# A mixture-of-experts kernel: down products issued three halves behind the gates instead of two, one buffer more for h and for its parts, and two more halves split

## The chip, the cores and the metric

The kernel runs on the 8 cores of one Trainium2 chip. Each core takes 8 of the 64 sequences (256 tokens) and all of the weights, and no core waits for another. The time is the device time, in microseconds (us), of the slowest of the eight cores. A profile of one execution on the slowest core shows each instruction of each engine: TensorE (PE; PEld is its weight load), VectorE (DVE), ScalarE (ACT), GpSimd (POOL), and SyncE (SP), whose queue issues the loads.

## The reference

`x` has 64 sequences of 32 tokens of 128 features, in float32. A first layer picks an adapter by the sequence's language and normalises; a second layer is a mixture of eight experts and one shared expert, all of which are computed for every token:

```python
x = x + _L0_cond_ref(...)            # adapter by language, layer norm, gamma and beta by language
# _L1_cond_ref, h = x:
g = jnp.einsum('bsd,edf->ebsf', h, Wg)
u = jnp.einsum('bsd,edf->ebsf', h, Wu)
expert_outs = jnp.einsum('ebsf,efd->ebsd', jax.nn.silu(g) * u, Wd)      # D = 128, F = 512
expert_output = jnp.einsum('be,ebsd->bsd', gating_probs, expert_outs)
shared = jnp.einsum('bsf,fd->bsd', jax.nn.silu(h @ Sg) * (h @ Su), Sd)
x = x + (1.0 - sg) * expert_output + sg * shared
```

## The kernel before

Features lie on the partitions and the core's 256 tokens along the free dimension. After the first layer (about the first 12 us of the profile) the nine experts are worked through as 18 **halves**, g = 0 to 17, two to an expert: a half is 256 of the expert's 512 hidden features, as two blocks of 128, so one half fills a PSUM bank of 128x512 for the gate and one for the up product. The gating factor of a sequence is multiplied into the input of the up product (`xs`).

**PE's order, written by hand.** For each g from 2 on, one *slot*: `gate(g)`, `up(g)`, then `down_of(g - LAG)`; after the last slot the down products that are left follow one after the other. All 18 down products add into one bank, `down_ps`. A product in full float32 is one `matmul` (L531, L550, and L576 for a down product); the profile shows two records for each. A **split** product takes a high part and a rest of both operands (type fp32r) and adds three products, high x high, rest x high, high x rest (helper `three`, L522 to L524). Gates and ups of all experts but the first are split. A down product is split only for the halves in the list `SPLIT`; the others go in full float32 straight from `h` and the loaded weights. In `SPLIT` before are 4, 5, 6, 8, 9, 10 and 12 to 16: of the halves from 4 on, 7, 11 and the last, 17, are missing.

**What feeds it.** Each engine runs its own queue in program order, and semaphores tie them together. For half g in slot g:

- ACT: `silu_of(g)` (L277, needs the gate; also the product of half g - 3); `h_high(g-1)` (L299, the high part of h) where half g - 1 is split; in odd slots `down_high` (L292, high part of the next expert's down weights), in even ones `input_high` (L287); up to slot 13 `weight_high` (L283, gate or up weights of two experts ahead).
- DVE: `product_of(g)` (L394, h = up x silu, one input in PSUM); `h_low(g-1)` (L413, the rest of h, both inputs in SBUF); in even slots `down_low` (L407); up to slot 13 `weight_low` (L390).
- POOL: in even slots `xs` (L254) for three experts ahead, in odd ones `xs_lo` (L258), both of SBUF alone, released by the silu and up of the slot.
- PE waits in `gate(g)` for the product of half g - 3, which frees the PSUM banks (there are NP = 3 of each), and for the weights' parts; in `down_of(g)` for `h_low(g)`, if it is split.

**Buffers.** `h` has NH = 4 buffers and `product_of(g)` waits for down product g - NH. `h_hi` and `h_lo` have NS = 2, and `h_high` of the n-th split half waits for the down product of the split half NS places before. `down_high` and `down_low` take all 512 columns of an expert's weights if its second half is in `SPLIT`, else 256:

```python
def split_cols(e):
    return slice(0, F) if HALVES * e + 1 in SPLIT else slice(0, F // HALVES)
...
up(g)
if g >= LAG:
    down_of(g - LAG)
```

SP issues every load in one row at the start, in the order of use; each weight tensor has its own place in SBUF, so no load waits for a buffer.

Of the kernel before, what the change touches and what calls it, by code (L numbers as in the profile page):

```python
# [19 lines left out]
def adapter_moe(nc, small, w2, tables, gate_up, down, outT):  # L20
# [23 lines left out]
    assert D == P and TT * P == N and B * S == N and CHUNK * 4 <= 2048 and HALVES == 2  # L44
    assert TAIL == 64 and B * E >= P - TAIL and TAIL + L <= P

    NP, NH, NW = 3, 4, 5
    LAG = 2
    WARM, FILL = 16, 3

    SPLIT = [4, 5, 6, 8, 9, 10, 12, 13, 14, 15, 16]
    SPLIT_DOWN = sorted({g // HALVES for g in SPLIT})
    NS = 2

    ctx = ExitStack()
    with ctx:
        def sb(name, shape, dt=F32):
            return ctx.enter_context(nc.sbuf_tensor(name, shape, dt))
# [48 lines left out]
        dn_lo = sb("dn_lo", [P, len(SPLIT_DOWN), F], F32R)  # L107
        h_hi = sb("h_hi", [P, NS, CHUNK], F32R)
        h_lo = sb("h_lo", [P, NS, CHUNK], F32R)
        result = sb("result", [P, N])  # L110
# [79 lines left out]
        def split_half(g):  # L190

            return SPLIT.index(g) if g in SPLIT else None

        def split_cols(e):

            return slice(0, F) if HALVES * e + 1 in SPLIT else slice(0, F // HALVES)

# [64 lines left out]
        def _(act):  # L262
# [31 lines left out]
            def h_high(g):  # L294
                n = split_half(g)
                act.wait_ge(s_h, g + 1)
                if n >= NS:
                    act.wait_ge(s_down, SPLIT[n - NS] + 1)
                nc.scalar.activation(h_hi[:, n % NS, :], h[:, g % NH, :], ACT.Copy).then_inc(s_hhi, 1)  # L299

# [31 lines left out]
        def _(dve):  # L332
# [77 lines left out]
            def h_low(g):  # L410
                n = split_half(g)
                dve.wait_ge(s_hhi, n + 1)
                nc.vector.tensor_tensor(h_lo[:, n % NS, :], h[:, g % NH, :], h_hi[:, n % NS, :].bitcast(F32),  # L413
                                        ALU.subtract).then_inc(s_hlo, 1)
# [33 lines left out]
        def _(pe):  # L448
# [95 lines left out]
            def up(g):  # L544
                e, half = divmod(g, HALVES)
                for k in range(PAIR):
                    f = slice((half * PAIR + k) * P, (half * PAIR + k + 1) * P)
                    ps = up_bank(g, k)[:, k * N:(k + 1) * N]
                    if e == 0:
                        mm = nc.tensor.matmul(ps, gu_raw[:, e, 1, f], xs[:, e, :], start=True, stop=True)  # L550
                    else:
                        mm = three(ps, gu_hi[:, e % NW, 1, f], gu_lo[:, e % NW, 1, f], xs_hi[:, e, :], xs_lo[:, e, :])
                    if k == PAIR - 1 or g == G - 1:
                        mm.then_inc(s_up, 1)

            def down_of(g):
                e, half = divmod(g, HALVES)
                n = split_half(g)
                if n is not None:
                    place = SPLIT_DOWN.index(e)  # L560
                    pe.wait_ge(s_dlo, place + 1)
                    pe.wait_ge(s_hlo, n + 1)
                    for k in range(PAIR):
                        d = slice((half * PAIR + k) * P, (half * PAIR + k + 1) * P)
                        cols = slice(k * N, (k + 1) * N)
                        mm = three(down_ps[:, 0:N], dn_hi[:, place, d], dn_lo[:, place, d],
                                   h_hi[:, n % NS, cols], h_lo[:, n % NS, cols], first=False, last=False)
                    mm.then_inc(s_down, 1)
                    return
                if half == 0:  # L570
                    pe.wait_ge(s_dn[e], 16)
                for k in range(PAIR):
                    if k == 0 or g == G - 1:
                        pe.wait_ge(s_h, g + 1 + k)
                    d = slice((half * PAIR + k) * P, (half * PAIR + k + 1) * P)
                    mm = nc.tensor.matmul(down_ps[:, 0:N], dn_raw[:, e, d], h[:, g % NH, k * N:(k + 1) * N],  # L576
                                          start=g == 0 and k == 0, stop=g == G - 1 and k == PAIR - 1)
                mm.then_inc(s_down, 1)
# [8 lines left out]
            for g in range(2, G):  # L587
# [14 lines left out]
# [3 lines that stand above are left out]
            for g in range(G - LAG, G):  # L605
                down_of(g)


def build_program(shapes, types, out_shape):
    nc = bass.Bass("TRN2", target_bir_lowering=False)  # L610
    args = [nc.dram_tensor(f"in_{name}", shapes[name], types[name], kind="ExternalInput").ap() for name in INPUTS]
    outT = nc.dram_tensor("outT", out_shape, F32, kind="ExternalOutput").ap()
    adapter_moe(nc, *args, outT)
    return nc
# [43 lines left out]
```

## Time and profile before

| | |
|---|---|
| time, 3 runs | 57.08 us median (57.02 to 57.32) |
| profiled execution | 56.67 us |
| its span on the slowest core (core 3) | 54.8 us (cores: 54.1 to 54.8) |
| busy in the span: PE, DVE, ACT, POOL | 50.6, 40.3, 33.8, 14.7 us |

The span runs from the first to the last instruction of a core; the 1.87 us between span and time lie around it. Busy time is the time in which an engine has at least one instruction at work. The records of PE and DVE overlap a little (a matmul's record lasts 0.28 us and the next begins 0.12 us after it), so the costs below are taken from start to start.

### The profile page before, as it was taken

The page shows a single profiled execution, that of the slowest core. Times are in us where ns is not written, and L with a number is a line of the kernel's source. Part 1 is how long each engine was busy: PE and PEld are TensorE (multiplying, and loading weights), DVE is VectorE, ACT ScalarE, POOL GpSimd, SP SyncE. Part 2 cuts the span into 40 slices and gives each one's busy share as a digit, 9 for nine tenths or more (in the row PEclk, how much of TensorE's full clock was granted, in tenths as well). Part 3 has the DMA queues.
Part 4 walks back from the last instruction along what each step waited for, and adds up shares of the span by engine and source line. Part 5 has one row for each costly group of instructions (what it writes and reads, how often), then busy time and mean ns, then how long its engine had stood idle before and what let it go on. Part 6 is the DMA issues. An engine that isn't in the chain of part 4 may idle for free.

```text
span 54.8 us, 1332 instructions; the slowest of 8 cores (54.1 to 54.8 us)
## 1 busy us (share of the span) xinstructions
PE 50.9 (93%) x370; PEld 47.1 (86%) x370; DVE 40.3 (74%) x77; ACT 33.9 (62%) x69; POOL 14.7 (27%) x28
## 2 busy tenths in 40 slices
PE   1999999999999999999999999999999999999900
PEld 1666799779889999999999999999999999999700
DVE  0205455729999995979799989999998898398330
ACT  0064152249997686397989867989949929564000
POOL 3820002509595260331413405405005000000000
PEclk9999999999999999999999999999999999999999
DMA  0399599997988999999511000000000000000002
GB/s 0 38 306 292 141 293 332 306 353 275 265 226 269 423 338 377 324 344 354 214 72 58 0 0 6 0 0 0 0 0 0 0 0 0 0 12 0 6 0 96
DMA packets 3051, 7.84 MB, mean 143 GB/s; under 512 B 346, under 2 KB 612, under 8 KB 3044
## 3 DMA queue, kind: packets, MB, share of 16 engines
q1 hardware_dynamic: 3024, 7.74, 45.7%
q8 instruction: 3, 0.05, 0.4%
q14 instruction: 4, 0.03, 0.3%
q10 hardware_dynamic: 20, 0.01, 0.1%
HBM read 7.62 MB, written 0.13 MB: 141 GB/s over the span
## 4 chain that ended last, share of the span: by engine, by line
PE 93%; DVE 1%; issue 1%; DVEq 0%
PE down_ps L576 11%; PE gate_ps L453 7%; PE up_ps L522 7%; PE gate_ps L522 7%; PE gate_ps L523 7%; PE gate_ps L524 7%; PE up_ps L524 7%; PE up_ps L523 7%; PE down_ps L522 5%; PE down_ps L524 5%; PE down_ps L523 5%; PE gate_ps L531 3%; PE up_ps L550 3%; PE gate_ps L460 3%; PE up_ps L490 2%; PE gate_ps L490 1%
## 5 line engine op out<-in xcount | busy, mean ns | idle before, releaser
L277 ACT ACTIVATE silu<-gate_ps 128x512 f32<-128x512 f32 x18 | 10.7, 596 | 6.3 <-PE gate_ps L524 6.2
L394 DVE TENSOR_TENSOR h<-up_ps,silu 128x512 f32<-128x512 f32 (+1 forms) x18 | 12.0, 673 | 3.2 <-ACT silu L277 2.8
L390 DVE TENSOR_TENSOR gu_lo<-gu_raw,gu_hi 128x512 fp32r<-128x512 f32 x16 | 11.6, 736 | 0.3
L522 PE MATMUL gate_ps<-x2T_hi,gu_hi 128*128 128x256 f32 x32 | 10.3, 323 | 0.0
L283 ACT ACTIVATE gu_hi<-gu_raw 128x512 fp32r<-128x512 f32 x16 | 9.7, 622 | 0.4 <-DMA gu_raw<-in_gate_up 0.4
L523 PE MATMUL gate_ps<-x2T_hi,gu_lo 128*128 128x256 f32 x32 | 9.0, 280 | 0.0
L524 PE MATMUL gate_ps<-x2T_lo,gu_hi 128*128 128x256 f32 x32 | 8.9, 279 | 0.0
L522 PE MATMUL up_ps<-xs_hi,gu_hi 128*128 128x256 f32 x31 | 8.8, 283 | 0.0
L524 PE MATMUL up_ps<-xs_lo,gu_hi 128*128 128x256 f32 x31 | 8.7, 281 | 0.0
L258 POOL TENSOR_TENSOR xs_lo<-xs,xs_hi 128x256 fp32r<-128x256 f32 x7 | 5.6, 794 | 11.7 <-ACT silu L277 11.7
L523 PE MATMUL up_ps<-xs_hi,gu_lo 128*128 128x256 f32 x31 | 8.7, 280 | 0.0
L413 DVE TENSOR_TENSOR h_lo<-h,h_hi 128x512 fp32r<-128x512 f32 x11 | 8.3, 755 | 0.0
L576 PE MATMUL down_ps<-h,dn_raw 128*128 128x256 f32 x28 | 7.2, 379 | 0.0
L299 ACT ACTIVATE h_hi<-h 128x512 fp32r<-128x512 f32 x11 | 6.9, 624 | 0.5 <-DVE h L394 0.5
L522 PE MATMUL down_ps<-h_hi,dn_hi 128*128 128x256 f32 x22 | 6.3, 285 | 0.0
L523 PEld LDWEIGHTS gate_ps<-x2T_hi,gu_lo 128*128 128x128 f32 x32 | 6.1, 190 | 0.2
L524 PE MATMUL down_ps<-h_lo,dn_hi 128*128 128x256 f32 x22 | 6.2, 283 | 0.0
L522 PEld LDWEIGHTS gate_ps<-x2T_hi,gu_hi 128*128 128x128 f32 x32 | 6.1, 189 | 0.2
L523 PE MATMUL down_ps<-h_hi,dn_lo 128*128 128x256 f32 x22 | 6.2, 282 | 0.0
L254 POOL TENSOR_TENSOR xs<-x2T,coef 128x256 f32<-128x256 f32 x6 | 4.5, 743 | 6.5 <-ACT silu L277 5.2
L524 PEld LDWEIGHTS gate_ps<-x2T_lo,gu_hi 128*128 128x128 f32 x32 | 6.1, 190 | 0.0
L522 PEld LDWEIGHTS up_ps<-xs_hi,gu_hi 128*128 128x128 f32 x31 | 5.8, 188 | 0.1
(95 smaller groups left out, 87.2 us busy)
## 6 DMA issues: line engine op xcount, KB each, us to landing
gu_raw<-in_gate_up SPq DMA_DIRECT2D x9, 512.0 KB, 13.5
dn_raw<-in_down SPq DMA_DIRECT2D x9, 256.0 KB, 15.0
small_in<-in_small SPq DMA_DIRECT2D x1, 329.5 KB, 3.4
w_in<-in_w SPq DMA_DIRECT2D x1, 192.0 KB, 3.5
outT<-result SPq DMA_DIRECT2D x1, 128.0 KB, 1.7
tables_in<-in_tables ACTq DMA_DIRECT2D x1, 10.0 KB
```

The costliest lines, as they stand in the source:

```text
L254: nc.gpsimd.tensor_tensor(by_batch(xs[:, e + 3, :]), by_batch(x2T[:, :]), each_token(coef[:, e + 3, :]), ALU.mult).then_inc(s_xs_pool, 1)
L258: nc.gpsimd.tensor_tensor(xs_lo[:, e + 2, :], xs[:, e + 2, :], xs_hi[:, e + 2, :].bitcast(F32), ALU.subtract).then_inc(s_xslo_pool, 1)
L277: nc.scalar.activation(silu[:, g % NP, :], gate_ps[g % NP][:, :], ACT.Silu).then_inc(s_silu, 1)
L283: nc.scalar.activation(gu_hi[:, e % NW, m, :], gu_raw[:, e, m, :], ACT.Copy).then_inc(s_whi, 1)
L299: nc.scalar.activation(h_hi[:, n % NS, :], h[:, g % NH, :], ACT.Copy).then_inc(s_hhi, 1)
L390: nc.vector.tensor_tensor(gu_lo[:, e % NW, m, :], gu_raw[:, e, m, :], gu_hi[:, e % NW, m, :].bitcast(F32), ALU.subtract).then_inc(s_wlo, 1)
L394: nc.vector.tensor_tensor(h[:, g % NH, cols], up_bank(g, k)[:, cols], silu[:, g % NP, cols], ALU.mult).then_inc(s_h, 1)
L413: nc.vector.tensor_tensor(h_lo[:, n % NS, :], h[:, g % NH, :], h_hi[:, n % NS, :].bitcast(F32), ALU.subtract).then_inc(s_hlo, 1)
L522: nc.tensor.matmul(ps, a_hi, b_hi, start=first, stop=False)
L523: nc.tensor.matmul(ps, a_lo, b_hi, start=False, stop=False)
L524: return nc.tensor.matmul(ps, a_hi, b_lo, start=False, stop=last)
L576: mm = nc.tensor.matmul(down_ps[:, 0:N], dn_raw[:, e, d], h[:, g % NH, k * N:(k + 1) * N], start=g == 0 and k == 0, stop=g == G - 1 and k ...
```

## The change

`LAG` goes from 2 to 3: in slot g, PE issues the down product of half g - 3; slot 2 has none, and three are left after the last slot's instead of two. `h` has five buffers instead of four (`NH`), and the parts of h three instead of two (`NS`). Halves 7 and 11 join `SPLIT`: their down products go as three fp32r products per block, `h_high` and `h_low` run for them, and `down_high` and `down_low` of experts 3 and 5 take 512 columns instead of 256. No other line changes.

```diff
-    NP, NH, NW = 3, 4, 5
-    LAG = 2
+    NP, NH, NW = 3, 5, 5
+    LAG = 3
     WARM, FILL = 16, 3
 
-    SPLIT = [4, 5, 6, 8, 9, 10, 12, 13, 14, 15, 16]
+    SPLIT = [4, 5, 6, 7, 8, 9, 10, 11, 12, 13, 14, 15, 16]
     SPLIT_DOWN = sorted({g // HALVES for g in SPLIT})
-    NS = 2
+    NS = 3
```

## Rows read from the trace of the kernel before

**Rows 1.** The page: PE's busy time, and its granted clock in 40 slices.

```profile
PE 50.6 (92%) x370; PEld 46.9 (85%) x370; DVE 40.3 (73%) x77; ACT 33.8 (62%) x69; POOL 14.7 (27%) x28
...
PEclk9999999999999999999999999999999999999999
```

**Rows 2.** Waits of PE, whole span: all of them.

```profile
PE gate_ps L453 <- PEq L610: 1.1, 1, 1.1
PE gate_ps L460 <- DMA small_in<-in_small: 0.3, 1, 0.3
```

**Rows 3.** Timeline of PE: start, length, engine, line, operation, tiles, forms, count.

```profile
16.88 1.03 PE L576 MATMUL down_ps<-h,dn_raw 128*128 128x256 f32 x4
...
28.96 0.28 PE L523 MATMUL gate_ps<-x2T_hi,gu_lo 128*128 128x256 f32 x1
...
31.08 0.28 PE L523 MATMUL gate_ps<-x2T_hi,gu_lo 128*128 128x256 f32 x1
...
32.36 1.03 PE L576 MATMUL down_ps<-h,dn_raw 128*128 128x256 f32 x4
...
33.34 0.28 PE L523 MATMUL gate_ps<-x2T_hi,gu_lo 128*128 128x256 f32 x1
...
34.64 0.32 PE L522 MATMUL down_ps<-h_hi,dn_hi 128*128 128x256 f32 x1
...
35.52 0.28 PE L523 MATMUL gate_ps<-x2T_hi,gu_lo 128*128 128x256 f32 x1
```

**Rows 4.** Timeline of PE, the second such stretch and the end.

```profile
39.76 0.28 PE L523 MATMUL gate_ps<-x2T_hi,gu_lo 128*128 128x256 f32 x1
...
42.02 0.28 PE L523 MATMUL gate_ps<-x2T_hi,gu_lo 128*128 128x256 f32 x1
...
44.17 0.28 PE L523 MATMUL gate_ps<-x2T_hi,gu_lo 128*128 128x256 f32 x1
...
50.40 0.32 PE L522 MATMUL down_ps<-h_hi,dn_hi 128*128 128x256 f32 x1
...
51.16 1.03 PE L576 MATMUL down_ps<-h,dn_raw 128*128 128x256 f32 x4
```

**Rows 5.** Timeline of DVE; in brackets the idle time before, and its releaser.

```profile
15.88 1.28 DVE L394 TENSOR_TENSOR h<-up_ps,silu 128x512 f32<-128x512 f32 x2
17.08 1.70 DVE L390 TENSOR_TENSOR gu_lo<-gu_raw,gu_hi 128x512 fp32r<-128x512 f32 x2
...
26.38 0.69 DVE L394 TENSOR_TENSOR h<-up_ps,silu 128x512 f32<-128x512 f32 x1 [0.30 <-ACT silu L277]
26.99 0.68 DVE L413 TENSOR_TENSOR h_lo<-h,h_hi 128x512 fp32r<-128x512 f32 x1
27.59 0.42 DVE L407 TENSOR_TENSOR dn_lo<-dn_raw,dn_hi 128x256 fp32r<-128x256 f32 x1
27.93 0.69 DVE L390 TENSOR_TENSOR gu_lo<-gu_raw,gu_hi 128x512 fp32r<-128x512 f32 x1
...
31.23 0.68 DVE L407 TENSOR_TENSOR dn_lo<-dn_raw,dn_hi 128x512 fp32r<-128x512 f32 x1
31.83 0.68 DVE L390 TENSOR_TENSOR gu_lo<-gu_raw,gu_hi 128x512 fp32r<-128x512 f32 x1
...
33.35 1.11 DVE L413 TENSOR_TENSOR h_lo<-h,h_hi 128x512 fp32r<-128x512 f32 x1
...
42.03 0.78 DVE L413 TENSOR_TENSOR h_lo<-h,h_hi 128x512 fp32r<-128x512 f32 x1
```

**Rows 6.** Timeline of ACT, an odd slot: its first two instructions, and the next slot's first.

```profile
36.41 0.60 ACT L277 ACTIVATE silu<-gate_ps 128x512 f32<-128x512 f32 x1 [0.22 <-PE gate_ps L524]
36.91 0.62 ACT L299 ACTIVATE h_hi<-h 128x512 fp32r<-128x512 f32 x1
...
38.53 0.60 ACT L277 ACTIVATE silu<-gate_ps 128x512 f32<-128x512 f32 x1
```

**Rows 7.** Timeline of POOL in slots 9 and 10.

```profile
33.17 0.74 POOL L258 TENSOR_TENSOR xs_lo<-xs,xs_hi 128x256 fp32r<-128x256 f32 x1 [1.90 <-ACT silu L277]
35.05 0.62 POOL L254 TENSOR_TENSOR xs<-x2T,coef 128x256 f32<-128x256 f32 x1 [1.14 <-ACT silu L277]
```

## The prediction, made before the changed kernel was run

> **What bounds the kernel now.** I read the page first: PE is busy in 50.6 of 54.8 us, DVE in 40.3, and the granted clock of PE stands at its full level in every slice [rows 1]. So the question is whether PE's busy time hides waits. The list of PE's waits has two entries, both ahead of the first real product, 1.1 and 0.3 us, and none in the 18 halves [rows 2]. But a record of a matmul lasts 0.28 us and the next starts about 0.12 us later, so a short wait can sit inside a "busy" engine; I therefore read PE's timeline from start to start. There the slots are even. With a split down product a slot takes 2.12 us (28.96 to 31.08); with one in full float32, that of half 7, the slot takes 2.26 (31.08 to 33.34) [rows 3]. In two places a first matmul of a down product lasts 0.32 us instead of 0.28, at 34.64 (half 8) and 50.40 (half 16) [rows 3, 4]: two delays of 0.04 us, the only ones I find from half 3 on. PE sets the end, and what shortens its row of matmuls shortens the time one for one, as long as no other engine comes too late.
>
> **Halves 7 and 11 split: what PE saves.** The slot that holds the unsplit down product and the slot behind it both run longer. Half 7: 33.34 - 31.08 = 2.26, then 35.52 - 33.34 = 2.18, of which 0.04 is the delay at 34.64; together 4.40 without it [rows 3]. Two split slots take 2 x 2.12 = 4.24, so the full float32 costs 0.16. Half 11: 44.17 - 39.76 = 4.41, so 0.17 [rows 4]. The change turns both into split ones: **0.33 us** less on PE.
>
> The Trainium skill (FP8 and Floating Point Precision, section TensorE Precision Notes) says that a true FP32 product takes four passes through the array; two products would then be eight passes against the six of a split half. Priced by passes of 0.12 us that would be an estimate of 0.24 us for a half and 0.47 for both; the slots show 0.16 and 0.17, and the sum goes by the slots.
>
> **LAG 3: what moves on PE.** No down product is added or dropped. Slot 2 loses its own, and one more stands behind the last slot; in all they cost the same. What can change is who waits.
>
> - *At the front* the gate of half 3 can start where the first down product stood, at 16.88 [rows 3], and needs the product of half 0. DVE did the products of halves 0 and 1 from 15.88 in 1.28 us, which is 0.60 and 0.68 from start to start, so the first ended at about 16.56 and the second at 17.16 [rows 5]: 0.3 us in hand. The gate of half 4 then comes at 16.88 + 12 x 0.12 + 0.86 (an unsplit down product: the 0.71 of a split one, six matmuls of 0.12, and the 0.16 above), about 19.1, and needs the second product (17.16) and weight rests that were done by 17.08 + 1.70 = 18.78 [rows 5]. I take nothing. If PE had to wait for the second product as well, it would be 17.16 - 16.88 = 0.28 us: the other end.
> - *In the middle and at the end* the two delays of 0.04 us go. The rest of h of half 8 was done at 33.35 + 1.11 = 34.46 [rows 5] for a down product due at 34.64; with LAG 3 that product stands a slot, 2.12 us, later. The one at 50.40 has two other down products ahead of it instead of one, 0.71 us more. **0.08 us** less. The last down product waits for the last silu and product; it too gets 0.71 us more air, so nothing new ends last.
>
> **More buffers.** The product of half g now waits for the down product of g - 5, which PE issues in slot g - 2, as it did for g - 4 at LAG 2. The high part of h waits for the split half three places before, whose down product stands ahead of the gate that the silu in front of it on ACT waits for anyway. Both waits are past when they are reached: nothing. No load is added or moved, on SP's queue or another.
>
> **What DVE and ACT pay.** DVE gets two rests of h, 0.60 us each from start to start (26.99 to 27.59), and two rests of down weights on 512 columns, 0.60 (31.23 to 31.83), instead of 256, 0.34 (27.59 to 27.93) [rows 5]: 2 x 0.60 + 2 x 0.26 = 1.72 us. An even slot then holds a product (0.61, from 26.38 to 26.99) and three more of 0.60, 2.41 us; an odd one 1.81; a pair 4.22, against 4.24 of PE. DVE is full but not over, up to slot 13; behind it the weight rests are gone, and a pair takes 3.02. On top come instructions drawn out beside POOL: 42.03 took 0.78 and 33.35 took 1.11 instead of 0.68 [rows 5]. How far may DVE fall behind? The tightest half before was 8, with nothing in hand; half 12 was done at 42.03 + 0.78 = 42.81, and its down product began at 44.17 - 0.84 = 43.33 (0.84 is 35.52 - 34.64 without the delay), 0.5 in hand [rows 3 to 5]. LAG 3 adds 2.12 to each. So even if none of the 1.72 us went into DVE's idle time (0.30 us of it ahead of 26.38), the parts would still come 0.4 us before PE asks. Price **0**, by that cover; without it, that is with LAG at 2, what of the 1.72 us finds no idle time would stand on PE's path. Behind a waiting down product on PE the next gate is queued, and for that ACT and DVE would wait. The product itself is less tight: that of half 9 had ended when 33.35 began, and the gate of half 12, which needs its banks, came one slot before 39.76, some 4 us later [rows 4, 5].
>
> ACT gets two high parts of h, at most 0.62 us each [rows 6], and two wider down parts. Its fullest slot before is an odd one with a silu, a high part of h, and down and weight parts on 512 columns: it fits into 38.53 - 36.41 = 2.12 us [rows 6], just a slot of PE. Slots 5 and 9 become such slots, and 8 and 12 get the lighter set of an even slot. Price 0.
>
> **Sum.** 0.33 + 0.08 = 0.41 us off the profiled execution's 56.67: 56.26. The median of the three runs lies 0.41 above that execution; the same gain on it gives 57.08 - 0.41 = **56.67 us**.
>
> **Rivals.**
>
> - *The gain is lost, no change that can be measured.* Either the front costs up to 0.28 us, which gives 56.95, or the parts come late by some tenths in slots 10 to 14. For it: DVE has hardly 0.02 us in hand for a pair of slots, so every drawn out instruction stays until slot 14. Against it: the 2.12 us. It gives 56.8 to 57.2.
> - *DVE falls behind in earnest: slower.* The place is slots 8 to 13, where PE would wait in the down product for the rest of h. A rest of h at 33.35 ended at 34.46, 0.55 us behind the end of POOL's instruction (33.17 + 0.74 = 33.91) [rows 5, 7]: it seems to have stood still until POOL was done. DVE without idle time has such instructions (two inputs in SBUF) at work for most of a slot, so POOL's five in slots 8 to 13 could each hold one up by their whole length: 3 x 0.74 + 2 x 0.62 = 3.46 us [rows 7]. With 1.72 that is 5.2 against the 2.1 to 2.6 in hand: PE would wait some 2.6 to 3.1, and the time would be about 59.5. It decides against the change from 2.1 + 0.41 = 2.5 us of lateness, that is from 0.8 us of such stops. Against it: POOL starts on the same silu as DVE's product, which reads PSUM and which the trace shows undisturbed at its 0.69, and a late DVE holds back POOL as well.
>   The Trainium skill (SBUF — State Buffer, section Who interferes with whom) says that a VectorE instruction with two inputs in SBUF and a GpSimd instruction that reads SBUF shut each other out, the second waiting until the first ends. The 1.11 us of this trace agrees; by that rule the harm depends on who starts first, which is why I leave the chance small.
> - *A split half is worth more than the slots show*, since with no unsplit one left in the middle PE keeps its pace. By two matmuls of 0.12 for a half it would be 0.48 + 0.08: 56.5 us. Against it: both stretches agree on 0.16 and 0.17.
>
> **Chances.** The forecast 0.68, lost gain 0.22, DVE behind 0.06, more than forecast 0.04. A difference of 0.5%, 0.29 us, is about what a measurement of this kernel can tell from none; the forecast is only 0.12 us beyond it, so I leave 0.06 of its 0.68 within. Faster 0.62 + 0.04 = 0.66; within 0.06 + 0.22 + 0.01 = 0.29; slower 0.05. The runs spread over 0.3 us, so the forecast's own range is 56.5 to 56.85; with half of the lost gain it reaches to 57.0. Low is 56.45, with the larger gain; that leaves out 0.1 of lost gain, the slow case and a little of the spread.
>
> **What the profile after would show.** Slots 9 and 13 at 2.12 us and no L576 between half 3 and half 17; the first unsplit down product 12 x 0.12 = 1.4 us later than 16.88; no first matmul of 0.32 us at a down product; the down product of half 17 starting some 0.4 us earlier, at about 50.75, counted from the same first gate. DVE's idle before its products shrinks in slots 8 to 13, with the rest of h still ahead of its down product by 1 us or so. Wrong would be: a gap on PE at the gates of halves 3 or 4 (the front), or first matmuls drawn out at the down products of halves 9 to 12 (DVE). Then PE was not the only one to set the pace.

## The result, and the profile after

Over 18 runs of each kernel the changed one took 56.61 us in the median, the one before 57.0; the ratio is **0.9914**, with a 95% interval of 0.9888 to 0.9941 (the two medians alone would give 0.9932). The forecast, 56.67 against 57.08, was 0.9928. The ratio leaves out slow runs (here those of 57.8 us and more), and as in most runs of the experiments below some cores had a mean granted clock of about 0.86 of full, the experiments give PE's stretch, defined next, on the cores at full clock, and a ratio only where there is one.

The start of a core's first gate varies by about a microsecond from core to core, so I compare PE's own stretch: from the start of the first gate (the first L531) to the start of the last down product (the last L576). It is 39.41 us before (11.75 to 51.16 on core 3) and 39.02 after (11.79 to 50.81 on core 0), and on all eight cores of either profile within 0.03 us of that. So **0.39 us** are gone from PE's row, where 0.41 were forecast.

The timeline of PE after, core 0 (columns as in the rows before): the first gate; the front; slots 9 and 10; slots 13 and 14; the end.

```profile
11.79 1.96 PE L531 MATMUL gate_ps<-x2T,gu_raw 128*128 128x128 f32 x16
...
16.93 0.28 PE L522 MATMUL gate_ps<-x2T_hi,gu_hi 128*128 128x256 f32 x1
...
18.33 1.03 PE L576 MATMUL down_ps<-h,dn_raw 128*128 128x256 f32 x4
...
30.41 0.28 PE L523 MATMUL gate_ps<-x2T_hi,gu_lo 128*128 128x256 f32 x1
...
32.53 0.28 PE L523 MATMUL gate_ps<-x2T_hi,gu_lo 128*128 128x256 f32 x1
...
34.65 0.28 PE L523 MATMUL gate_ps<-x2T_hi,gu_lo 128*128 128x256 f32 x1
...
35.93 0.28 PE L522 MATMUL down_ps<-h_hi,dn_hi 128*128 128x256 f32 x1
...
38.89 0.28 PE L523 MATMUL gate_ps<-x2T_hi,gu_lo 128*128 128x256 f32 x1
...
43.13 0.28 PE L523 MATMUL gate_ps<-x2T_hi,gu_lo 128*128 128x256 f32 x1
...
50.09 0.28 PE L522 MATMUL down_ps<-h_hi,dn_hi 128*128 128x256 f32 x1
...
50.81 1.03 PE L576 MATMUL down_ps<-h,dn_raw 128*128 128x256 f32 x4
```

Slots 9 and 10 together are 34.65 - 30.41 = 4.24 us, against 4.44 before (4.40 and the delay) [rows 3]; slots 13 and 14 are 43.13 - 38.89 = 4.24 against 4.41 [rows 4]. The down products of halves 8 (35.93) and 16 (50.09) begin with a matmul of 0.28, not 0.32. At the front the gate of half 3 starts at 16.93, right behind the last up matmul, and nothing waits.

All of PE's waits after, as before [rows 2]:

```profile
PE gate_ps L453 <- PEq L610: 1.1, 1, 1.1
PE gate_ps L460 <- DMA small_in<-in_small: 0.4, 1, 0.4
```

DVE after, core 0, slots 8 to 9 and 10 to 11, and the rest of h of half 16 near the end:

```profile
30.56 0.68 DVE L413 TENSOR_TENSOR h_lo<-h,h_hi 128x512 fp32r<-128x512 f32 x1
31.16 0.69 DVE L407 TENSOR_TENSOR dn_lo<-dn_raw,dn_hi 128x512 fp32r<-128x512 f32 x1
31.76 0.69 DVE L390 TENSOR_TENSOR gu_lo<-gu_raw,gu_hi 128x512 fp32r<-128x512 f32 x1
32.36 0.69 DVE L394 TENSOR_TENSOR h<-up_ps,silu 128x512 f32<-128x512 f32 x1
32.96 0.82 DVE L413 TENSOR_TENSOR h_lo<-h,h_hi 128x512 fp32r<-128x512 f32 x1
...
36.12 0.68 DVE L390 TENSOR_TENSOR gu_lo<-gu_raw,gu_hi 128x512 fp32r<-128x512 f32 x1
36.72 0.68 DVE L394 TENSOR_TENSOR h<-up_ps,silu 128x512 f32<-128x512 f32 x1
...
48.85 0.69 DVE L413 TENSOR_TENSOR h_lo<-h,h_hi 128x512 fp32r<-128x512 f32 x1 [0.32 <-issue]
```

POOL after, in slots 9 and 11:

```profile
32.50 0.74 POOL L258 TENSOR_TENSOR xs_lo<-xs,xs_hi 128x256 fp32r<-128x256 f32 x1 [1.90 <-ACT silu L277]
...
36.40 1.00 POOL L258 TENSOR_TENSOR xs_lo<-xs,xs_hi 128x256 fp32r<-128x256 f32 x1 [1.53 <-ACT silu L277]
```

The rest of h of half 7 is new at 30.56. A pair of slots on DVE is 36.72 - 32.36 = 4.36 us here, without a gap in it. The rest of half 8 ends at 32.96 + 0.82 = 33.78, 2.15 us ahead of its down product at 35.93. I call this distance the time *in hand*; of halves 4 to 14 half 8 has the least. Behind the last slot there is less: the rest of half 16 ends at 48.85 + 0.69 = 49.54, only 0.55 us ahead of its down product at 50.09, as the lag put one down product more in front of it and not a whole slot. And POOL's `xs_lo` of slot 11 comes at 36.40 into the weight rest that DVE began at 36.12, and takes 1.00 us instead of 0.74: this time POOL waited for DVE.

### The profile page after: what moved, and what is told of

Same layout as the page of the kernel before. It is cut to its first block, busy times and chain, and to the rows that moved or that the text cites. A ratio compares the mean times of both kernels' runs of the same rounds, so it can differ in the third digit from the quotient of the medians.

```text
span 54.5 us, 1350 instructions; the slowest of 8 cores (53.5 to 54.5 us)
## 1 busy us (share of the span) xinstructions
PE 50.2 (92%) x374; PEld 46.7 (86%) x374; DVE 40.9 (75%) x79; ACT 35.2 (65%) x71; POOL 15.1 (28%) x28
## 4 chain that ended last, share of the span: by engine, by line
PE 86%; DMA 7%; issue 1%; DVE 1%; DVEq 0%
PE down_ps L576 8%; DMA small_in<-in_small 7%; PE up_ps L522 7%; PE gate_ps L522 7%; PE gate_ps L523 7%; PE gate_ps L524 7%; PE up_ps L524 7%; PE up_ps L523 7%; PE down_ps L524 6%; PE down_ps L522 6%; PE down_ps L523 6%; PE gate_ps L531 3%; PE up_ps L550 3%; PE gate_ps L460 3%; PE up_ps L490 2%; PE gate_ps L490 1%
## 5 line engine op out<-in xcount | busy, mean ns | idle before, releaser
L413 DVE TENSOR_TENSOR h_lo<-h,h_hi 128x512 fp32r<-128x512 f32 x13 | 9.1, 699 | 0.3 <-issue 0.3
L299 ACT ACTIVATE h_hi<-h 128x512 fp32r<-128x512 f32 x13 | 8.1, 624 | 0.5 <-DVE h L394 0.5
L524 PE MATMUL down_ps<-h_lo,dn_hi 128*128 128x256 f32 x26 | 7.4, 283 | 0.0
L523 PE MATMUL down_ps<-h_hi,dn_lo 128*128 128x256 f32 x26 | 7.3, 282 | 0.0
L522 PE MATMUL down_ps<-h_hi,dn_hi 128*128 128x256 f32 x26 | 7.3, 282 | 0.0
L524 PEld LDWEIGHTS up_ps<-xs_lo,gu_hi 128*128 128x128 f32 x31 | 5.8, 188 | 0.0
```

Of the source, the lines that this page charges most:

```text
L522: nc.tensor.matmul(ps, a_hi, b_hi, start=first, stop=False)
L523: nc.tensor.matmul(ps, a_lo, b_hi, start=False, stop=False)
L524: return nc.tensor.matmul(ps, a_hi, b_lo, start=False, stop=last)
```

## The experiments

**1. One part without the other.** First the lag and the buffers alone, from the changed kernel:

```diff
-    SPLIT = [4, 5, 6, 7, 8, 9, 10, 11, 12, 13, 14, 15, 16]
+    SPLIT = [4, 5, 6, 8, 9, 10, 12, 13, 14, 15, 16]
```

> LAG 3 with five buffers of h and three of its parts, but halves 7 and 11 left unsplit. Measured on PE from the start of the first gate to the start of the last down product (39.41 us before, 39.02 after the change). Theory, PE's row of matmuls is all that counts: only the two delays of 0.04 us go, 39.33 us on PE, ratio 0.9985. Rival, the lag itself brings the gain: 39.0 us and ratio 0.992 without any split.

Measured: 39.35 us on four cores. The lag alone is worth 0.06 (lag and buffers were changed together in every run, so what the buffers do by themselves is not shown).

Then the two splits alone, from the kernel before:

```diff
-    SPLIT = [4, 5, 6, 8, 9, 10, 12, 13, 14, 15, 16]
+    SPLIT = [4, 5, 6, 7, 8, 9, 10, 11, 12, 13, 14, 15, 16]
```

> Halves 7 and 11 split at LAG 2 with four buffers of h and two of its parts. As the prediction had it (no cover without the lag): DVE's extra 1.72 us find little idle time and PE waits at the down products of halves 8 to 14, 39.8 us or more on PE against 39.41 before, no gain or slower. Rival, DVE's idle time takes nearly all of it: after the change the rests of h came 2.15 to 2.8 us ahead of their down products, and a slot is 2.12, so at LAG 2 some 0 to 0.3 us would be in hand, and PE would need 39.1 to 39.2 us, ratio 0.994.

Measured: 39.34 us (39.33 to 39.36 on four cores), between the two expectations. The splits alone are worth 0.07, and both together 0.39: neither part brings the gain by itself. The timelines of PE, DVE and POOL at the worst place, the down product of half 8 in this run, core 0:

```profile
34.05 0.36 PE L522 MATMUL down_ps<-h_hi,dn_hi 128*128 128x256 f32 x1
34.24 0.28 PE L523 MATMUL down_ps<-h_hi,dn_lo 128*128 128x256 f32 x1
```

```profile
33.02 0.88 DVE L413 TENSOR_TENSOR h_lo<-h,h_hi 128x512 fp32r<-128x512 f32 x1
```

```profile
32.61 0.75 POOL L258 TENSOR_TENSOR xs_lo<-xs,xs_hi 128x256 fp32r<-128x256 f32 x1 [1.95 <-ACT silu L277]
```

The rest of h ends at 33.90, and PE takes it at 34.05, 0.15 later than the matmul before would have let it, and the next matmul follows after 0.19 instead of 0.12: 0.22 us at this place. Three more first matmuls of 0.32 to 0.33 (29.63, 42.60 and one at the end) add some 0.13. That is 0.35, against 0.08 before: of the 0.33 that the splits save, 0.27 go into new waits.

**2. The price of an unsplit half.** From the changed kernel:

```diff
-    SPLIT = [4, 5, 6, 7, 8, 9, 10, 11, 12, 13, 14, 15, 16]
+    SPLIT = [16]
```

> The changed kernel with only half 16 of the down products split: twelve more are in full float32, which also takes their high parts and rests from ACT and DVE. By the price of the slots, 0.16 us for each half, PE needs 39.02 + 12 x 0.16 = 40.94 us, ratio 1.026. Rival, passes of 0.12 us, two more for each half: 39.02 + 2.88 = 41.9 us, ratio 1.043.

Measured: 40.89 us (40.89 to 40.90 on four cores). (40.89 - 39.02) / 12 = **0.156 us for a half**; the slots were 2.27 to 2.29 long instead of 2.12. The price read from two stretches holds over twelve halves.

**3. Two more halves split.** From the changed kernel, with expert 1's high part issued ahead of the loop on ACT:

```diff
-    SPLIT = [4, 5, 6, 7, 8, 9, 10, 11, 12, 13, 14, 15, 16]
+    SPLIT = [2, 3, 4, 5, 6, 7, 8, 9, 10, 11, 12, 13, 14, 15, 16]
...
             weight_high(2, 1)
+            down_high(1)
```

> The changed kernel with halves 2 and 3 split as well (expert 1's down weights get their parts, the high one issued on ACT ahead of slot 2). DVE gets 1.8 us more, and has hardly any idle time from slot 5 to 14 to take it. Theory: PE saves another 0.32 us, and the rests of h, 2.15 us ahead of their down products at the tightest, still come just in time: 38.7 us on PE, ratio 0.986. Rival: DVE is now the bound and PE waits in slots 10 to 15: 39.0 us or more.

Measured: 41.38 us, 2.36 more than the changed kernel, where PE should have saved 0.32. PE's waits in it (core 0; lines are one further on than in the kernels above; the list counts idle time only, and read from start to start the late down products make up about 2.7 us):

```profile
PE down_ps L523 <- DVE h_lo L414: 1.4, 4, 0.4
```

Its DVE, one pair of slots, and the POOL instructions beside it:

```profile
28.42 1.23 DVE L391 TENSOR_TENSOR gu_lo<-gu_raw,gu_hi 128x512 fp32r<-128x512 f32 x1
29.57 0.68 DVE L395 TENSOR_TENSOR h<-up_ps,silu 128x512 f32<-128x512 f32 x1
30.17 0.80 DVE L414 TENSOR_TENSOR h_lo<-h,h_hi 128x512 fp32r<-128x512 f32 x1
...
33.30 1.23 DVE L391 TENSOR_TENSOR gu_lo<-gu_raw,gu_hi 128x512 fp32r<-128x512 f32 x1
```

```profile
27.79 1.31 POOL L258 TENSOR_TENSOR xs_lo<-xs,xs_hi 128x256 fp32r<-128x256 f32 x1 [2.24 <-ACT silu L277]
29.80 0.62 POOL L254 TENSOR_TENSOR xs<-x2T,coef 128x256 f32<-128x256 f32 x1 [0.71 <-ACT silu L277]
```

This is the second rival of the prediction, DVE in earnest behind. The pair takes 33.30 - 28.42 = 4.88 us on DVE, 0.64 more than PE's 4.24, in pair after pair. POOL's `xs_lo`, released by silu, finds DVE late by more than one instruction; it waits while DVE does the rest of the down weights (to about 28.5) and then runs at the time of the *weight rest* instead of the product. The weight rest takes 1.23 us instead of 0.68: it ends at 29.65, 0.55 us behind POOL's 29.10. Another 0.12 is in the rest of h at 30.17.

**4. Late once, and a slot of air more.** Two runs on whether the total of DVE's work or its meeting with POOL makes this. First, the changed kernel with 1.8 us more on DVE, once:

```diff
                 product_of(g)
+                if g == 8:
+                    dve.wait_ge(s_dn[0], 16)
+                    for i in range(3):
+                        nc.vector.tensor_tensor(scratch[:, i, :], dn_raw[:, 0, :], dn_raw[:, 0, :], ALU.subtract)
```

> The changed kernel with three more instructions on DVE, once, in slot 8 behind the product: a rest of 128x512 into a scratch tile that nothing reads, 1.8 us in all. Theory, only the total counts: the rests of h came 2.15 us ahead of their down products at the tightest, so PE does not notice, 39.0 us from first gate to last down product. Rival, a late DVE keeps losing: POOL starts on silu as before and then meets DVE's two-input instructions instead of the product, some 0.6 us for each xs_lo of slots 9, 11 and 13, and PE waits: 39.8 us or more.

Measured: 40.54 us, 1.52 more. The rival holds: 1.8 us of lateness, less than the 2.15 in hand, cost 1.52, since DVE kept losing: 4.76 us for a pair of slots (35.13 to 39.89 from product to product), 0.52 more than PE's. Timelines of DVE, POOL and PE (core 0; lines a few further on again):

```profile
30.97 1.89 DVE L434 TENSOR_TENSOR scratch<-dn_raw 128x512 f32<-128x512 f32 x3
...
38.73 1.23 DVE L391 TENSOR_TENSOR gu_lo<-gu_raw,gu_hi 128x512 fp32r<-128x512 f32 x1
```

```profile
38.16 1.25 POOL L259 TENSOR_TENSOR xs_lo<-xs,xs_hi 128x256 fp32r<-128x256 f32 x1 [2.48 <-ACT silu L278]
```

```profile
41.31 0.35 PE L527 MATMUL down_ps<-h_hi,dn_hi 128*128 128x256 f32 x1 [0.27 <-DVE h_lo L414]
```

Again the weight rest ends 0.55 us behind POOL (39.96 against 39.41), some six microseconds after the three were over. Then experiment 3 with LAG 4, six buffers of h and four of its parts:

```diff
-    NP, NH, NW = 3, 5, 5
-    LAG = 3
+    NP, NH, NW = 3, 6, 5
+    LAG = 4
...
-    NS = 3
+    NS = 4
```

> LAG 4, six buffers of h, four of its parts, with halves 2 and 3 split too (that gave 41.38 us on PE at LAG 3). If DVE were late once by a fixed amount, another slot of 2.12 us would cover it: 38.7 us. If DVE loses 0.6 us in each pair of slots, the lag puts off the wait but does not end it: 39.3 to 40.5 us.

Measured: 41.36 us on four cores, no better than 41.38 and more than either line expected. A slot more of air at the down products doesn't help, since PE then waits at the ups for the late weight rests:

```profile
33.48 0.35 PE L523 MATMUL up_ps<-xs_hi,gu_hi 128*128 128x256 f32 x1 [0.39 <-DVE gu_lo L391]
```

**5. POOL tied to DVE's place in its queue.** POOL's instructions in the loop need neither silu nor up; these waits only set when they start. Instead, for g from 2 on, POOL waits for the weight rest ahead of the product:

```diff
-                pool.wait_ge(s_silu, g + 1)
-                pool.wait_ge(s_up, g + 1)
+                if g < 2:
+                    pool.wait_ge(s_silu, g + 1)
+                    pool.wait_ge(s_up, g + 1)
+                else:
+                    pool.wait_ge(s_wlo, g + 2)
```

With the three more DVE instructions:

> As the run before with the three more instructions, but POOL's start in slots 2 to 13 tied to the DVE instruction ahead of the product (a count of weight rests) instead of to silu and up, so that POOL runs beside the product however late DVE is. Theory, only the total counts: same as the run before. Rival, the meeting with POOL is what a late DVE pays: no loss here, 39.0 to 39.1 us.

Measured: 40.05 us, half a microsecond better than 40.54 but far from 39.0. With halves 2 and 3 split:

> Halves 2 and 3 split at LAG 3, with POOL's start tied to the DVE instruction ahead of the product. If POOL's xs_lo against DVE's two-input instructions made the 41.38 us, a pair of slots on DVE is back at 4.22 us and PE needs 38.7 us, ratio 0.986, faster than both kernels. If DVE's own 1.8 us made it, 41 us or more.

Measured: 39.63 us on cores 0 and 1, instead of 41.38: of the 2.68 us above the 38.70 expected, 1.75 are gone, and they came from the meeting with POOL. The rest is still that meeting, as DVE and POOL of the second run show (core 0):

```profile
34.82 0.96 DVE L417 TENSOR_TENSOR h_lo<-h,h_hi 128x512 fp32r<-128x512 f32 x1
...
36.91 0.78 DVE L417 TENSOR_TENSOR h_lo<-h,h_hi 128x512 fp32r<-128x512 f32 x1
```

```profile
34.50 0.73 POOL L261 TENSOR_TENSOR xs_lo<-xs,xs_hi 128x256 fp32r<-128x256 f32 x1 [1.95 <-DVE gu_lo L394]
```

POOL gets its word some 0.3 us after the product has begun (34.50 against 34.22) and so reaches into the rest of h: 0.28 there and 0.10 in the next slot. A pair of slots was 4.6 us (25.60 to 30.22 from rest to rest).

**6. POOL released one DVE instruction earlier.** If POOL already stands waiting when the weight rest ends, its work should lie beside the product. So it is released when the instruction ahead of the weight rest ends:

```diff
-                pool.wait_ge(s_silu, g + 1)
-                pool.wait_ge(s_up, g + 1)
+                if half == 1 and e in SPLIT_DOWN:
+                    pool.wait_ge(s_dlo, SPLIT_DOWN.index(e) + 1)
+                elif half == 0 and split_half(g - 2) is not None:
+                    pool.wait_ge(s_hlo, split_half(g - 2) + 1)
+                else:
+                    pool.wait_ge(s_silu, g + 1)
+                    pool.wait_ge(s_up, g + 1)
```

With the three more DVE instructions:

> The changed kernel with the three more DVE instructions in slot 8 (40.54 us on PE with POOL released by silu, 40.05 tied to the instruction ahead of the product), POOL released one DVE instruction earlier still. If being late costs only where POOL meets two-input instructions, the 1.8 us lie within the 2.15 in hand: 39.0 to 39.2 us. If not, about 40 us again.

Measured: 39.0 to 39.04 us. The same 1.8 us of lateness that cost 1.52 now costs nothing: the 2.15 in hand cover it. Here too POOL waits inside the weight rest behind the three, and the weight rest keeps its length (core 0):

```profile
30.94 1.88 DVE L439 TENSOR_TENSOR scratch<-dn_raw 128x512 f32<-128x512 f32 x3
...
33.95 0.68 DVE L396 TENSOR_TENSOR gu_lo<-gu_raw,gu_hi 128x512 fp32r<-128x512 f32 x1
```

```profile
34.23 1.00 POOL L264 TENSOR_TENSOR xs_lo<-xs,xs_hi 128x256 fp32r<-128x256 f32 x1 [3.34 <-DVE dn_lo L413]
```

On the changed kernel alone:

> The changed kernel with that release of POOL and nothing else. There DVE was late only by some tenths and no product's pair was drawn out much, so both theories say no change, 39.0 us on PE; a POOL that starts ahead of a weight rest and holds it up would show as 39.1 us or more.

Measured: 39.01 to 39.04 us, no change. With halves 2 and 3 split:

> Halves 2 and 3 split at LAG 3, with POOL released one DVE instruction earlier than in the last run: by the rest of down weights or of h that stands ahead of the weight rest, so that POOL's turn comes when that weight rest ends and its work lies beside the product. If the meeting with POOL is the whole of DVE's loss, a pair of slots on DVE is 4.2 to 4.3 us and PE needs 38.7 to 38.9 us, faster than both kernels. Rival, DVE's own 1.8 us is too much for the 2.15 us in hand: 39.2 us or more.

Measured: **38.70 us** on PE (38.69 to 38.72 on eight cores), ratio to the kernel before **0.9766** (0.9609 to 0.9923, from few runs). PE's row is 0.32 shorter than after the change and 0.71 shorter than before; 0.71 us are 1.2% of 57.0, and I would trust that rather than the middle of the wide interval. DVE and POOL, and PE's end (core 3):

```profile
32.27 0.70 DVE L396 TENSOR_TENSOR gu_lo<-gu_raw,gu_hi 128x512 fp32r<-128x512 f32 x1
32.87 0.70 DVE L400 TENSOR_TENSOR h<-up_ps,silu 128x512 f32<-128x512 f32 x1
33.47 0.70 DVE L419 TENSOR_TENSOR h_lo<-h,h_hi 128x512 fp32r<-128x512 f32 x1
```

```profile
32.57 1.00 POOL L263 TENSOR_TENSOR xs_lo<-xs,xs_hi 128x256 fp32r<-128x256 f32 x1 [1.53 <-DVE dn_lo L413]
```

```profile
50.64 1.03 PE L582 MATMUL down_ps<-h,dn_raw 128*128 128x256 f32 x4
```

POOL's record begins at 32.57 inside the weight rest and is 1.00 long; DVE's instructions follow one another every 0.60 us, and no product, rest of h or weight rest is drawn out. At LAG 4 with the same release:

> The same release of POOL at LAG 4, with six buffers of h and four of its parts. If DVE keeps its pace, the added slot of air takes the last waits at the down products: 38.7 us. Rival, at LAG 4 it is the weight rests that PE waits for, as in the run at LAG 4 before: the same as at LAG 3 or more.

Measured: 38.70 us, ratio 0.9758 (0.9439 to 1.0076). The added slot of air finds nothing left to take.

## Why the prediction was right, and where it was not

- **PE sets the end: shown.** 0.39 us less on PE's row, 0.39 less in the median. (That the median met the forecast within 0.06 us is partly luck, as the runs spread over more than that; PE's row, 0.39 against 0.41, is the better test.) The waits of PE are the same two as before.
- **A split half saves 0.16 to 0.17 on PE: shown,** at 0.156 over twelve halves. Two halves at that price are 0.31, and with the 0.08 of the two delays 0.39; the 0.02 over the forecast lies in this term, read from differences of a few hundredths.
- **Why the estimate by passes was too dear.** The four records of an unsplit half span 1.03 us [rows 3] and one alone lasts 0.38 in the trace, so they start 0.217 apart: 0.87 us for the half, against 6 x 0.118 = 0.71. The Trainium skill (FP8 and Floating Point Precision, section TensorE Precision Notes) has four passes for a true FP32 product, eight for the half, which makes an estimate of 0.87 / 8 = 0.11 us for each; the trace shows two records for a product, not the passes themselves, so it doesn't contradict the count but doesn't show it either. My estimate priced each pass at the 0.12 of an fp32r matmul, and experiment 2 shows that this is too dear.
- **The two delays of 0.04: shown,** 0.06 by the lag alone, 0.08 as read.
- **Nothing at the front: shown.** The gate of half 3 started in line at 16.93, and the slots behind it have no gap.
- **Price 0 for DVE and ACT, by cover of the lag: right in the sum, and the lag is needed.** Without it 0.27 of the 0.33 went into waits. But the text let one expect more of that loss than it was: with 1.72 us more on DVE, PE's waits grew by 0.27. The rest went into idle time of DVE and, in part, into a shorter stop beside POOL (the rest of half 8 took 0.88 there and 1.11 before). In the changed kernel the rests of h up to half 14 came 2.15 us ahead or more, not the 0.4 to 1 us that I named; only at the end, with 0.55 for half 16, was it that little.
- **The step that failed: "LAG 3 adds 2.12 to each", taken as a store of time that any lateness up to it may use.** 1.8 us of lateness cost 1.52. The store holds only as long as DVE doesn't go on losing, and in experiments 3 and 4 it did, 0.5 to 0.64 us in each pair of slots. The prediction had this mechanism, as the second rival, but with two faults. It measured the danger by the sum of the stops, from 0.8 us on, and not by when POOL comes; and it argued against it that a late DVE holds back POOL. That is so while POOL comes during the *last* instruction ahead of the product, as at 36.40 after; if it comes one instruction earlier, it slips in behind that one and holds up the next. At slot 11 the changed kernel stood 36.40 - 36.12 = 0.28 us from there. So the rival was nearer than its 0.06 said; it didn't come because DVE's pair, 4.2 to 4.4 us, stayed close to PE's 4.24. Nothing in the prediction gave this distance: that it was enough was luck.
- The Trainium skill (SBUF — State Buffer, section Who interferes with whom) has the rule that the two shut each other out for a whole instruction, and that the order of issue decides which of them waits. The runs here agree: where POOL came first, the drawn-out DVE instruction ends 0.54 to 0.55 us behind POOL's record, in the kernel before [rows 5, 7], in the split alone, and in experiments 3 and 4; where DVE came first, POOL's record took 1.00 us instead of 0.74 (at 36.40 after, and in experiment 6). Experiments 5 and 6 change nothing but when POOL comes, and with it that order.

## What to carry to other kernels

Here, with one engine's row full, a longer lag was worth 0.06 us by itself and a cheaper matmul that loads a nearly full helper 0.07, but the two together 0.39; so try such changes together, and measure each alone to see what it pays. Count time in hand only against a helper that keeps its pace: where its loss grew with its lateness, an added slot only moved the wait (experiment 4). When two engines shut each other out, release the unimportant one from the important one's place in its queue, early enough that it already stands waiting when the harmless instruction begins, and not from an event that coincides with it only when all is on time.

## What was not expected of the hardware

A POOL instruction that has to wait has its wait in its record: `xs_lo` is up to 1.31 us long where a DVE instruction with two inputs in SBUF was at work when it came (1.00 at 36.40 after, 1.31 at 27.79 in experiment 3), while the same instruction that comes beside a DVE product (one input in PSUM) takes 0.73 to 0.75 and leaves the product at 0.68 or 0.69. PE's stretch from first gate to last down product repeats within 0.05 us on all eight cores before and after, a far finer measure than the whole time with its spread of 0.3 us and more.
